# Two GATv2 layers on one core: sums issued ahead of the carried lines, one slot instead of two on GpSimd, and the finish of a layer joined with what follows it

## The edit

In the edge stage, TensorE's order in a step becomes: expand, turn of the ends, turn of the final maxima, sums, then the turned carried lines and the factor, then the turn of a finished chunk's scores (`by_row`). `summed` counts each half of a group's sums, and VectorE adds a half when it is there. GpSimd weighs slot 0 alone and does so one group later; VectorE weighs slots 1 to 3. The last chunk, which has two groups, starts its maximum at its own last group, and its exponents are written once, where VectorE reads them too. During the edge stage the bias and the next layer's weights are loaded. The linear stage of the second layer is gone as a stage: it is interleaved with the finish of the first, by pieces of five tiles, with the linear part of the score taken from TensorE through weights times attention (WA), and with the own weighing and the residual on VectorE. The last finish is joined with the norm: TensorE sums X, x1 and the gelu through the identity, ScalarE copies the sum back, and VectorE does the statistics by pieces. Changes of indentation, and the DMA lines of stores that only moved, are left out.

```diff
-        for layer, (Wl, Wr, att, bias) in enumerate(gat):
+        Wl, Wr, att = gat[0][0:3]
...
+        for layer, (_, _, _, bias) in enumerate(gat):
...
-                def chunk_at(t, lag):
-                    u = (t - lag) // WG
-                    return u if (t - lag) % WG == 0 and 0 <= u < NW else None
+                def chunk_at(t, past):
+                    for u in range(NW):
+                        if WG * u + groups(u) - 1 + past == t:
+                            return u
+                    return None
...
-                        for q in range(NG + RING - 2):
-                            a = q - RING + 2
+                        for q in range(NG + RING - 1):
+                            a = q - RING + 1
                             if a >= 0:
                                 pool.wait_ge(exps, 2 * (a // WG) + 2)
-                                weigh(pool, a, 0, 2, slots(a, 0, 2)[:, :, D:XW]).then_inc(by_pool, 1)
+                                weigh(pool, a, 0, 1, slots(a, 0, 1)[:, :, D:XW]).then_inc(by_pool, 1)
...
                             if t + 1 < NG:
                                 expand(t + 1)
-                            u = chunk_at(t, WG - 1)
+                            u = chunk_at(t, 1)
+                            if u is not None:
+                                pe.wait_ge(ends_ready, u + 1)
+                                pe.transpose(by_head(LASTS)[:, :, 1:K + 1], FWD[:, P:P + 1], ident[:, :])
+                                pe.transpose(by_head(FIRSTS)[:, :, 1:K + 1], BWD[:, 0:1], ident[:, :]).then_inc(in_rows, 1)
+                            v = chunk_at(t, 2)
+                            if v is not None:
+                                pe.wait_ge(maxima, v + 1)
+                                pe.transpose(FINAL, BWD[:, 0:P], ident[:, :]).then_inc(final, 1)
+                            a = t - LAG
+                            if 0 <= a < NG:
+                                pe.wait_ge(hots, a + 1)
+                                pe.wait_ge(exps, 2 * (a // WG) + 2)
+                                pe.wait_ge(by_pool, a + 1)
+                                pe.wait_ge(by_dve, a + 1)
+                                for k in range(2):
+                                    if a:
+                                        pe.wait_ge(added, 2 * a - 1 + k)
+                                    for g in (2 * k, 2 * k + 1):
+                                        ins = pe.matmul(sums[k][:, 0:RW], OH[:, a % 2, g, :], slots(a, g, g + 1)[:, 0, :], start=(g % 2 == 0), stop=(g % 2 == 1))
+                                    ins.then_inc(summed, 1)
+                            if u is not None:
+                                pe.wait_ge(copied, u + 1)
+                                pe.transpose(CARRIED[:, 0:1], ENDS[:, 0:P], ident[0:1, 0:1])
+                                pe.transpose(CARRIED[:, 1:2], ENDS[:, P:2 * P], ident[0:1, 0:1])
+                                pe.matmul(FACTOR, LN[0:1, u % 2, KX:KX + P], DROP, start=True, stop=True).then_inc(grow_ready, 1)
+                            u = chunk_at(t, 0)
                             if u is not None:
                                 pe.wait_ge(scored, WG * u + groups(u))
                                 if u:
                                     pe.wait_ge(shifted, 2 * u)
                                 pe.transpose(BY_ROW, SC[:, u % 2].rearrange("p h k -> p (h k)"), ident[:, :]).then_inc(by_row, 1)
-                            u = chunk_at(t, WG)
...
-                            u = chunk_at(t, WG + 1)
...
-                                pe.wait_ge(added, 2 * a)
-                                for g in range(G):
-                                    ins = pe.matmul(sums[g // 2][:, 0:RW], OH[:, a % 2, g, :], slots(a, g, g + 1)[:, 0, :], start=(g % 2 == 0), stop=(g % 2 == 1))
-                                ins.then_inc(summed, 1)
...
-                                dve.wait_ge(exps, 2 * (a // WG) + 1)
-                                weigh(dve, a, 2, G, EXPS[:, G * (a % WG) + 2:G * (a % WG) + G, :]).then_inc(by_dve, 1)
+                                last = a // WG == NW - 1
+                                dve.wait_ge(exps, 2 * (a // WG) + (2 if last else 1))
+                                weigh(dve, a, 1, G, slots(a, 1, G)[:, :, D:XW] if last else EXPS[:, G * (a % WG) + 1:G * (a % WG) + G, :]).then_inc(by_dve, 1)
...
-                    def _(pool):
...
-                        pool.wait_ge(share_ready, 1)
-                        for k in range(PIECES):
-                            pool.wait_ge(rows_in[k], 16)
-                            pool.tensor_tensor(split(XL[:, piece(k)]), split(XL[:, piece(k)]), by_head(SHARE[:, piece(k)]), ALU.mult).then_inc(own_ready, 1)
-                        for k in range(PIECES):
-                            pool.wait_ge(gelu_ready, k + 1)
-                            pool.tensor_tensor(Xv[:, piece(k)], Xv[:, piece(k)], XL[:, piece(k)], ALU.add)
...
+                def merge(dve, link, k, part):
+                    Y = XL[:, piece(k)]
+                    A = ACC[:, piece(k), 0:D]
+                    if part == 0:
+                        link(dve.tensor_tensor(split(A), split(A), by_head(EDGE[:, piece(k)]), ALU.mult))
+                    if part == 1:
+                        dve.wait_ge(rows_in[k], 16)
+                        link(dve.tensor_tensor(split(Y), split(Y), by_head(SHARE[:, piece(k)]), ALU.mult))
+                    if part == 2:
+                        link(dve.tensor_tensor(Y, Y, A, ALU.add))
+                    if part == 3:
+                        dve.tensor_tensor(Y, Y, VEC[:, 0, :].unsqueeze(1).broadcast_to([P, EACH, D]), ALU.add).then_inc(gelu_in, 1)
...
+                if layer < len(gat) - 1:
...
+                            shares(dve, link)
+                            for p in range(4):
+                                merge(dve, link, 0, p)
+                            weights()
+                            residual(0)
+                            for t in range(NT):
+                                k, i = t // EACH, t % EACH
+                                s = t % 4
+                                dve.wait_ge(rows_copied, t + 1)
+                                if t >= 2:
+                                    dve.wait_ge(self_ready, t - 1)
+                                Zt = ZR[:, t % 2, :, 0:C]
+                                dve.tensor_tensor(Zt, LR[:, s, 0, 0:D].rearrange("p (h c) -> p h c", c=C),
+                                                  LR[:, s, 1, 0:D].rearrange("p (h c) -> p h c", c=C), ALU.add).then_inc(z_ready, 1)
+                                if k + 1 < PIECES:
+                                    for p in {0: (0,), 1: (1, 2), 2: (3,)}.get(i, ()):
+                                        merge(dve, link, k + 1, p)
+                                    if i == 3:
+                                        residual(k + 1)
+                                if t:
+                                    own(t - 1)
+                                dve.wait_ge(z_ready, t + 1)
+                                dve.scalar_tensor_tensor(Zt, Zt, 0.0, VEC[:, 2, :].rearrange("p (h c) -> p h c", c=C), ALU.max, ALU.mult).then_inc(weighted, 1)
+                            own(NT - 1)
+                else:
...
+                            exponents(act)
+                            for k in range(PIECES + 2):
+                                if k < PIECES:
+                                    gelu(act, k)
+                                if 1 <= k <= PIECES:
+                                    for t in range((k - 1) * EACH, k * EACH):
+                                        copy(t)
+                                if k >= 2:
+                                    own = slice((k - 2) * EACH, (k - 1) * EACH)
+                                    act.wait_ge(moments, k - 1)
+                                    act.activation(RSTD[:, own, 0], MOM[:, own, 1], ACT.Sqrt).then_inc(rooted, 1)
...
+                                pe.matmul(psum_x[t % 4][:, 0:D], ident[:, :], Xv[:, t, :], start=True, stop=False)
+                                pe.matmul(psum_x[t % 4][:, 0:D], ident[:, :], X1[:, t, :], start=False, stop=False)
+                                pe.wait_ge(gelu_ready, t // EACH + 1)
+                                pe.matmul(psum_x[t % 4][:, 0:D], ident[:, :], XL[:, t, :], start=False, stop=True).then_inc(joined, 1)
...
+                            for k in range(PIECES):
+                                for p in range(4):
+                                    merge(dve, link, k, p)
+                                if k >= 2:
+                                    scale(k - 2)
+                                if k:
+                                    moments_of(k - 1)
+                            scale(PIECES - 2)
+                            moments_of(PIECES - 1)
+                            scale(PIECES - 1)
```

(158 more changed lines are left out.)

268 lines of the change are left out of this document (176 added, 92 removed).

## What the kernel has to compute

```python
def _gatv2_layer(x, src, dst, Wl, Wr, att, b):
    xl = (x @ Wl).reshape(n, H, C)
    xr = (x @ Wr).reshape(n, H, C)
    e = jax.nn.leaky_relu(xl[src] + xr[dst], NEG_SLOPE)
    score = jnp.einsum('ehc,hc->eh', e, att)
    smax = jax.ops.segment_max(score, dst, num_segments=n)
    ex = jnp.exp(score - smax[dst])
    denom = jax.ops.segment_sum(ex, dst, num_segments=n)
    alpha = ex / jnp.maximum(denom[dst], 1e-16)
    out = jax.ops.segment_sum(alpha[:, :, None] * xl[src], dst, num_segments=n)
    return out.reshape(n, H * C) + b
...
for Wl, Wr, att, b in ((Wl0, Wr0, att0, b0), (Wl1, Wr1, att1, b1)):   # self loops are added to src, dst
    tmp = _gatv2_layer(x, src, dst, Wl, Wr, att, b)
    x = x + jax.nn.gelu(tmp, approximate=False)
...
x = _layernorm(x + _L1_gnn_ref(...))
```

## Baseline

| What | Value |
|---|---|
| Time before, median of 3 runs (range) | 2686.52 us (2684.28 to 2690.26) |
| Profiled execution: its own time / its span | 2687.72 us / 2685.9 us |
| Mean granted TensorE clock | 0.883 of full speed |
| Busy over the span: PE / DVE / POOL / ACT | 1996.8 / 1633.4 / 1672.6 / 1053.7 us |
| Busy from 2000 to 2550 us (edge stage, second layer): PE / DVE / POOL / ACT | 512.65 / 438.46 / 446.19 / 322.11 us of 550, clock 1.00 |

### Profiler output for the unedited kernel

One profiled execution on the slowest core, in us unless ns is written; L12 is line 12 of the kernel. 1 busy time (PEld: TensorE's weight loads), 2 busy tenths in 40 slices (PEclk: granted clock), 3 DMA queues, 4 the chain that ended last, 5 costly groups with the idle time before them and its releaser, 6 DMA issues. The chain is left out here.

```text
span 2685.9 us, 31616 instructions
## 1 busy us (share of the span) xinstructions
PE 1996.8 (74%) x7420; PEld 1410.1 (52%) x7420; DVE 1633.4 (61%) x3367; ACT 1053.7 (39%) x2689; POOL 1672.6 (62%) x1709
## 2 busy tenths in 40 slices
PE   1566556553799867699999999826699999999940
PEld 0344344332677763466666666613366666666620
DVE  9311111110566557488888888877578787787866
ACT  0233333332000024365556555524356555565620
POOL 3377777777100022788888888643688888888734
PEclk9776775777899988899999999968899999999975
DMA  3254353433798602544444444411444444444531
GB/s 91 65 123 122 120 119 120 116 121 88 225 264 265 213 29 82 130 114 112 113 114 113 114 113 112 74 49 50 124 110 114 114 113 110 115 113 113 95 98 48
DMA packets 208663, 311.71 MB, mean 116 GB/s; under 512 B 33444, under 2 KB 167590, under 8 KB 208519
## 3 DMA queue, kind: packets, MB, share of 16 engines
q0 software_dynamic: 64512, 171.82, 23.6%
q1 hardware_dynamic: 143847, 138.05, 19.8%
q10 hardware_dynamic: 160, 0.20, 0.0%
HBM read 243.75 MB, written 72.66 MB: 118 GB/s over the span
## 5 line engine op out<-in xcount | busy, mean ns | idle before, releaser
L1035 POOL DMA_INDIRECT gath<-gather_table,SRCI x880 | 842.8, 958 | 259.5 <-issue 224.0
L600 POOL DMA_INDIRECT rows_by_src<-gath,node x440 | 430.5, 978 | 155.7 <-issue 129.9
L571 PE MATMUL p_expd<-X,OHT 128*128 x880 | 323.0, 534 | 230.0 <-DVE OHT L543 229.9
L1095 PE MATMUL p_sums<-gath,OH 128*128 128x272 f32 x1760 | 464.3, 409 | 29.0 <-DVE node L1166 18.6
L1054 PE MATMUL p_expd<-gath,ident 128*128 128x512 f32 x880 | 419.5, 599 | 34.3 <-DMA gath<-gather_table,SRCI 33.8
L1058 PE MATMUL p_expd<-node,OHT 128*128 x1760 | 416.8, 380 | 0.0
L1058 PEld LDWEIGHTS p_expd<-node,OHT 128*128 128x128 f32 x1760 | 335.6, 191 | 140.5 <-issue 106.2
L571 PEld LDWEIGHTS p_expd<-X,OHT 128*128 128x128 f32 x880 | 225.2, 267 | 324.8 <-issue 282.6
L1095 PEld LDWEIGHTS p_sums<-gath,OH 128*128 128x128 f32 x1760 | 331.4, 196 | 103.1 <-issue 34.9
L1112 DVE SCALAR_TENSOR_TENSOR work<-p_expd,VEC 128x512 f32<-128x512 f32 x440 | 283.1, 685 | 118.5 <-PE p_expd L1058 108.6
L584 ACT ACTIVATE gath<-p_expd,node 128x256 f32<-128x256 f32 x440 | 172.3, 475 | 391.3 <-DVE gath L546 334.6
(11 more groups left out here) (242 smaller groups left out, 2053.6 us busy)
## 6 DMA issues: line engine op xcount, KB each, us to landing
gath<-rows_by_src SPq DMA_DIRECT2D x122, 514.0 KB, 4.5
LBC<-local_rows SPq DMA_DIRECT2D x330, 128.0 KB, 3.2
gath<-gather_table,SRCI POOLq DMA_INDIRECT x880, 2.9
rows_by_src<-gath,node POOLq DMA_INDIRECT x440, 3.4
gather_table<-gath SPq DMA_DIRECT2D x50, 132.0 KB, 1.8
node<-gather_table SPq DMA_DIRECT2D x10, 640.0 KB, 7.8
x<-X SPq DMA_DIRECT2D x5, 640.0 KB, 4.0
gath<-x SPq DMA_DIRECT2D x1, 3200.0 KB, 17.0
```

The source lines that it names most:

```text
L571: ins = pe.matmul(expd[q % 2][:, g // 2, (g % 2) * D:(g % 2 + 1) * D], OHT[:, q % 2, g * P:(g + 1) * P], Xv[:, bass.ds(tiles[g // 2], 1), ...
L600: pool.indirect_dma_start(sup_d[:, :], bass.IndirectOffsetOnAxis(POSI[:, i:i + 1], 0), U[:, q % 4, g, :], None, bounds_check=EP - 1, oob_i ...
L1035: pool.indirect_dma_start(ROWS[:, i % (RING * G), 0:XW], None, tab_d[:, :], bass.IndirectOffsetOnAxis(SRCI[:, i:i + 1], 0)).then_inc(gathe ...
L1095: ins = pe.matmul(sums[g // 2][:, 0:RW], OH[:, a % 2, g, :], slots(a, g, g + 1)[:, 0, :], start=(g % 2 == 0), stop=(g % 2 == 1))
```

## Forecast, written ahead of the run

The prediction took TensorE to set the pace in the edge stages. It summed 36 (edge chunks) + 6 (drains) + 28 (between the layers) + 5 (end) = 75 us gained, so 2612 us, range 2580 to 2648.

## Measured

The kernel now needs 1.4% less time.

The changed kernel took 2649.18 us, median of 6 runs (2645.94 to 2651.25), against 2687.35 us before; the ratio is 0.9859, 95% interval 0.9846 to 0.9871. It is faster by 38 us, half of the 75 us forecast, and 1.2 us above the top of the range. The profiled execution had a span of 2645.7 us at a mean granted clock of 0.89.

A forecast was written before the change was run, and what follows sets the result against it.

The forecast's parts named there:

- The edge stages: Edge stages of both layers: half of TensorE's 1.62 us carry wait returns, 55 x 0.65 = 36 us, plus 6 us in drains.
- VectorE's third slot: Edge stage: VectorE weighs a third slot, going from 0.68 to an estimated 0.95 us a step, which its slack just holds.
- the last chunk's earlier maximum: End of each edge stage: the earlier maximum gives about 3 us in each drain, 6 us.
- TensorE sets the pace, GpSimd gets free: Edge stages: TensorE is the limit, busy 512.65 of 550 us; GpSimd gets about 0.5 us a step free.
- The stretch between the layers: Joined finish and linear stage between the layers: some 111 us before, 28 us less after.
- 25 tiles of 2.6 us: Joined stretch between the layers: tiles at former 1.9 us plus the narrow products, 83 us.
- The last stage: Joined finish and norm at the end: VectorE waits for ScalarE's gelu, root and table loads; only some 5 of 89 us go.
- The strongest way to the other side: Edge stages: VectorE limits each chunk, 1.5 us longer, 82 us against 39 us gained elsewhere: 2730 us; slower given 0.05.

## Review

### Why the prediction was right in direction and wrong in size

The main cause of the measured outcome: the change gained 40 us in the two edge stages, and nothing in the two joined stages. With the edge stage changed alone the kernel took 2646.1 us (ratio 0.9855), with the whole change 2649.18 us (0.9859). The forecast was 2612 us, range 2580 to 2648, and of its 75 us of gain 33 were to come from the joined stages. There the engines stood waiting for each other instead: TensorE 26.7 us for the residual between the layers, and VectorE 19.6 us for a square root in the last stage.

1. **The edge stages, forecast 42 us, measured 39.7.** Right in size, in part by luck. The forecast was that half of TensorE's wait of 1.62 us for the carried line would come back, put at 0.65 us a chunk of four groups, since the second half of the sums still waits for an addition behind the carry. A chunk fell from 23.88 to 23.10 us, 0.78 us. The second half does still wait, but only 0.20 us; the waits of a chunk fell to 0.41 us, and about 0.3 us of what that freed was lost again in the sums, now begun twice (2.47 us with a wait of 0.20, instead of 1.94). VectorE's third slot took 0.95 us as estimated.

   The other part, 6 us for the last chunk's earlier maximum, did not come as a gain. By the starts of the carried lines, the 25 chunk intervals after the first and before the last give 20 and 21 us in the two layers, 41 together where 36 was put, and the last interval 5.5 and 7.7 us more; but the first interval grew from 28.2 to 34.0 and from 29.2 to 35.4 us, and in the second layer 2.5 us more passed after the last line. Start and end together so cost 2 us instead of giving 6. GpSimd's first weighing now stands behind one more gathered group, 5 us of issue, which would account for most of the longer start; no run tested it.

2. **"TensorE sets the pace, GpSimd gets free": the picture was incomplete.** The prediction had TensorE as the limit and counted the slot taken from GpSimd only as time set free there. But GpSimd was as full as TensorE: four gathers and one weighing of two slots take 5.98 us, four times that is the 23.9 us of a chunk. With two slots back on GpSimd and the new order kept, a chunk took 24.1 us and the kernel 2692.0 us; with one slot on GpSimd and the old order, 23.88 us and 2684.0 us. Neither half gives anything in the steady part, both together give 0.78 us a chunk. The sum came out right because both were changed at once, which is luck: the prediction did not see the second limit. The trace of the kernel before had shown it: a group takes GpSimd 1.06 us of weighing, four gathers of 0.95 to 0.99 us, and 0.16 or 0.30 us before each, and the next group follows at once, though the page calls GpSimd 62% busy over the span.

3. **The stretch between the layers, forecast 28 us less, measured 2.6 more. This is the step that failed:** the joined stretch was put at 6 us of shares, 12 us of start and "25 tiles of 2.6 us", 83 us in all, with TensorE's own time for a tile, as if nothing ever stopped it. A tile did take 2.34 us when TensorE ran, and the start before the first tile was 17.3 us as forecast (18). But the 25 tiles took 96.6 us on TensorE, 3.9 each, and 4.2 us more passed to the next layer's first gather, for which the forecast had no term: 118.0 us. (The stretch before was put at 111 us and measured 115.4.)

   Of the 96.6 us, 58.5 are 25 tiles at 2.34 us, 26.7 are waits, and the other 11.4 are mostly work at the lower clock. The finish of piece k+1 is done by VectorE and ScalarE between the tiles of piece k, and is over only after the fourth tile, so TensorE stood 26.7 us in four waits for the residual. After each it ran at a granted clock of 0.50, the 1.2 GHz level: the product of a tile took 3.5 to 3.6 us instead of 1.88. VectorE then waited about 4.5 us each time for the first tile to come through. So a piece takes 18.9 to 20.6 us, the interval between residuals, against 5 x 2.34 = 11.7 us.

   The Trainium skill ("TensorE: Matmul & The Clock Gate", Part 1: The HAM clock gate) has TensorE at 1.2 GHz after idling and at 2.4 GHz when kept busy; the trace agrees, with 0.50 from 1788 to 1792 us, around the first product after a wait of 6.26 us, and 1.00 from 1794 to 1798 us, when TensorE was busy throughout.

   Three further kernels tried to get it back: with the finish two pieces ahead the stretch fell by 12.0 us (kernel 2638.8 us), with a deeper buffer of own scores by 1.2 us more (2638.2 us, no change clear of the noise), and with the gelu later it rose by 3.5 us again (2643.5 us). Each time one wait went, another in-order engine took it up: the residual on VectorE, then the gelu on ScalarE, then the residual again. So 13.2 of the 30.6 us that were missing (28 + 2.6) could be had by distance; the other 17 did not come back in any kernel tried. In the best of these kernels the tiles still took 83.3 us on TensorE: 58.5 at 2.34 us each, 16.3 of waits for turned tiles, 8.5 of the rest, mostly at the lower clock. Whether these waits can be removed, or VectorE, busy 62.4 of 90 us there, would take their place as the limit, stays open.

4. **The last stage, forecast 5 us less, measured 1.4 more.** The mechanism was right: VectorE waits for ScalarE, which alternates gelu and square root. It was undersized. The wait was 6.53 us in each of three pieces: a gelu, four copies, a fifth copy whose sum TensorE had to make first, at a granted clock of 0.50, a table load of 1.28 us and the root. With the root ahead of the gelu and the copies, nothing else changed, the kernel took 2630.9 us, and the last stretch 72.1 us instead of 91.3.

5. **The strongest way to the other side did not come.** VectorE was to become the limit of a chunk and make it 1.5 us longer. The chunk became 0.78 us shorter; VectorE shows only in the two waits of 0.2 us a chunk, though it was busy 473.7 of 550 us after the change, against 438.5 before.

### What to carry to other kernels

Before two stages are joined, walk one period through the in-order queue of every engine and ask when each cross-engine result is issued and when it is wanted; the sum of busy times is a floor, not a forecast. The joined stages gave back all their gain here, 18 us of it to the order of three operations on ScalarE, and each stop of TensorE was paid again in the clock (a product of 3.6 us for 1.88) and in a wait of VectorE of 4.5 us behind it. And where two engines have the same period, price a change only as the pair: each half alone was worth nothing, together they were worth 0.78 us in each of about 55 chunks. An engine's period is its busy time and the gaps between its own instructions; the busy share alone hid GpSimd's.

### What the runs showed of the hardware

A 128-row gather by indirect DMA costs GpSimd 0.95 us and 0.30 us more to the next, 1.25 us each, and lands 2.9 us after the issue in the median. The four gathers of a group so take 5.0 us of GpSimd here, whatever else it is given.

A table load on ScalarE took 1.28 us, and the next activation began within 0.02 us of its end. The Trainium skill ("ScalarE: Activation LUTs", What ACT_TABLE_LOAD costs) gives 1283 ns for the load, which the trace bears out, and 1380 ns of drain beside it at every switch, for which the rows here leave no room. The copy before the load ends at 2591.39 + 0.38 = 2591.77 us, the load runs from 2591.80 to 2593.08 us, and the root starts at 2593.09 us:

```profile
2591.39 0.38 ACT L1530 ACTIVATE X<-p_x 128x256 f32<-128x256 f32 x1 [2.20 <-PE p_x L1554]
2591.80 1.28 ACT L1542 ACT_TABLE_LOAD   x1
2593.09 0.21 ACT L1542 ACTIVATE RSTD<-MOM 128x5 f32<-128x5 f32 x1
```

VectorE's operation over five tiles took 3.52 us beside a GpSimd operation, and 1.48 us when GpSimd was idle (at 2624.49 us); both are in the last finish of the kernel before:

```profile
2602.55 16.59 POOL L1325 TENSOR_TENSOR node<-node,work 128x1280 f32<-128x1280 f32 x5 [14.56 <-DVE work L1344]
2602.78 3.52 DVE L1350 TENSOR_TENSOR node<-node,work 128x1280 f32<-128x1280 f32 x1
```

In the joined stretch of the changed kernel GpSimd's copy of one tile takes 1.45 us where it starts behind such an operation, and 0.40 us where it starts ahead of it; then VectorE's operation takes 1.63 us in place of 1.49:

```profile
1780.73 1.49 DVE L1357 TENSOR_TENSOR node<-node 128x1280 f32<-128x1280 f32 x1
...
1781.04 1.45 POOL L1405 COPY node<-gath 128x256 f32<-128x256 f32 x1 [1.68 <-ACT gath L1428]
...
1801.06 0.40 POOL L1405 COPY node<-gath 128x256 f32<-128x256 f32 x1 [1.93 <-ACT gath L1428]
...
1801.17 1.63 DVE L1357 TENSOR_TENSOR node<-node 128x1280 f32<-128x1280 f32 x1
```

The Trainium skill ("SBUF — State Buffer", SBUF: two separate sides) has a VectorE operation with two SBUF inputs and a GpSimd operation that reads SBUF exclude each other from one port pair, and the one that starts first keeps it for its whole instruction. The copy agrees: it ends at 1782.49 us, some 0.3 us after VectorE's end at 1782.22 us.
